# A graph network's setup: the edges' mixing coefficients on GpSimd beside the node index

## The chip, the cores and the metric

The kernel runs on one core of one Trainium2 chip. The metric is device time in microseconds (us) of one launch. The core's engines are named as in the profile: PE (matmul), PEld (its weight loads), DVE (VectorE), ACT (ScalarE), POOL (GpSimd) and SP (SyncE, which only issues DMAs here). Each has an instruction stream of its own; they meet at semaphores.

## The reference

Two layers of a relational graph convolution with 50000 nodes, 50000 edges, 128 features, 8 edge types and 4 basis matrices, then a block of graph attention with a feed-forward network. What the change touches is the first part:

```python
for l in range(2):
    W = einsum('rb,bdf->rdf', w_coe[l], bases[l])   # a matrix per edge type, mixed from 4 bases
    T = einsum('nd,rdf->rnf', h, W)
    msg = T[etype, src] * norm
    agg = segment_sum(msg, dst, N)
    h = relu(batch_norm(agg + h @ self_loop[l]))
...
```

The kernel multiplies each gathered row with the 4 bases of a layer and mixes the 4 results per edge with `w_coe[l, type of the edge, b]`. So each edge needs 2 x 4 coefficients, chosen by its type: the mixing coefficients.

## The kernel before, in words

The edges stand in 400 tiles (`TILES`) of 128 lanes; a per-edge number is a table of 128 partitions by 400 columns. `c.edge` has 17 fields (`FIELDS`) for each edge, next to each other in a partition: the rank of its destination, the 8 mixing coefficients (from field `COE` = 1), and the one-hot of its type (8 fields from `KIND` = 9). The convolutions read it later, four tiles at a time.

The program is a row of phases (`Phase`), each a block with a program for each engine that it uses. `Phase.close` clears the phase's semaphores and has all engines wait for each other (`all_engine_barrier`; its instructions are recorded at lines 111, 112 and 119). So no phase begins before the one ahead of it has ended on every engine. The setup is, in this order: `load_constants`, `arrange_edges`, `sort_edges` (skipped on the chip, as the edges come sorted), `rank_edges`, `weigh_edges`, `fold_embedding`, `find_pairs`; then come the two convolutions with their node updates, the attention, its projection, the feed-forward network and the last normalisation.

- `weigh_edges` (L564) is a phase of its own, all on DVE. L573 writes the one-hot of the types, 128 x 400 x 8, by comparing `typ_f` with `iota`. Then 8 types times 8 coefficients follow, each an instruction over 400 columns: for type 0 a TENSOR_SCALAR (L584, one-hot times weight), for the other seven a SCALAR_TENSOR_TENSOR (L588, one-hot times weight plus what is there), which alternate between the table and 8 spare tiles. Each waits for the one that wrote its operand.
- `fold_embedding` (L592) folds the embedding matrix into the first layer's bases and self loop: one transpose (L608), four matmuls, some 20 short DVE instructions.
- `find_pairs` (L639) builds the node index: for each pair of nodes the row at which the sums of its edges will be found. Its loop has 100 steps (`STEPS`) of four tiles. A step is, on DVE, one TENSOR_TENSOR that writes `hot_p` (L674: `iota` against `place_p`, 128 x 4 x 128) and four TENSOR_SCALAR that write `hot_f` (L678, 128 x 196 each); on PE four matmuls (L659) that add `hot_p` transposed times `hot_f` to one PSUM tile `hist`. There are four buffers (`U`) of each, so that DVE may be four steps ahead of PE. After the loop ten short DVE instructions (L690 to L699) turn `hist` into `pair_i`, `skip` and `some`.

POOL has no part in these phases. It fills a few constants at the start (L242 to L259), and from the first convolution on it issues the indirect DMAs that gather rows by index (L744, L922, L1025), which the profile lists under DMA_INDIRECT on POOL.

Of the kernel before, what the change touches and what calls it, by code (L numbers as in the profile page):

```python
# [13 lines left out]
NODES, EDGES, D, P = 50000, 50000, 128, 128  # L14
TYPES, BASES, LAYERS = 8, 4, 2
# [9 lines left out]
PAIRS = GROUPS * 2  # L25
CARRY = 2
EDGES_T = P - CARRY
TILES = -(-EDGES // (EDGES_T * UT)) * UT
# [9 lines left out]
COE = 1  # L38
KIND = COE + LAYERS * BASES
# [14 lines left out]
def timeline(eng, full, tail, depth, body, unroll=U):  # L54

    total = full + (1 if tail else 0)
    lo = -(-(depth - 1) // unroll) * unroll
    rounds = (full - lo) // unroll  # L60

    def peeled(t):
        def at(s):
            k = t - s
            if 0 <= k < total:
                return Step(unroll, k // unroll, k % unroll, P if k < full else TAIL_P)
        body(at)

    for t in range(lo):
        peeled(t)  # L70
    with eng.Fori(lo // unroll, lo // unroll + rounds) as i:
        for h in range(unroll):
            body(lambda s: Step(unroll, i + (h - s) // unroll, (h - s) % unroll))
    for t in range(lo + unroll * rounds, total + depth - 1):
        peeled(t)
# [40 lines left out]
def start(eng, sems, steps=U, counts=1):  # L116

    for q in sems:
        eng.sem_inc(q, steps * counts)  # L119
# [8 lines left out]
def after(s, back=0):  # L128

    return s.k + (1 - back + s.u)  # L130
# [39 lines left out]
def bc(ap, n):  # L170

    ap = ap.unsqueeze(len(ap.shape))
    return ap.to_broadcast(list(ap.shape[:-1]) + [n])


def mid(ap, n):

    ap = ap.unsqueeze(1)
    return ap.to_broadcast([ap.shape[0], n] + list(ap.shape[2:]))
# [381 lines left out]
    ph.close()  # L561


def weigh_edges(nc, c):  # L564


    ph = Phase(nc, "coe")
    hot_set, chain = ph.sem("hot_set"), ph.sem("chain")
    spare = ph.sb2("spare", [P, TILES], n=LAYERS * BASES)
    with nc.Block() as block:  # L570
        @block.vector
        def _(dve):
            nc.vector.tensor_tensor(c.edge[:, :, KIND:], bc(c.typ_f[:, :], TYPES), mid(c.iota[:, 0:TYPES], TILES), ALU.is_equal)\  # L573
                .then_inc(hot_set, 1)
            dve.wait_ge(hot_set, 1)
            n = LAYERS * BASES
            for r in range(TYPES):
                for l in range(LAYERS):
                    for b in range(BASES):
                        k = l * BASES + b  # L580
                        into = c.edge[:, :, COE + k]
                        w = c.coe[:, l, r * BASES + b:r * BASES + b + 1]
                        if r == 0:
                            nc.vector.tensor_scalar(spare[k][:, :], c.edge[:, :, KIND + r], w, None, ALU.mult).then_inc(chain, 1)  # L584
                            continue
                        dve.wait_ge(chain, (r - 1) * n + k + 1)
                        of, to = (spare[k][:, :], into) if r % 2 else (into, spare[k][:, :])
                        nc.vector.scalar_tensor_tensor(to, c.edge[:, :, KIND + r], w, of, ALU.mult, ALU.add).then_inc(chain, 1)  # L588
    ph.close()


def fold_embedding(nc, c):  # L592


# [41 lines left out]
    ph.close()  # L636


def find_pairs(nc, c):  # L639


    ph = Phase(nc, "find")
    hot_p, hot_f = ph.sb2("hot_p", [P, UT, P], n=U), ph.sb2("hot_f", [P, UT, PAIRS], n=U)
    zeros, hist = ph.sb("zeros", [P, P]), ph.ps("hist", [P, PAIRS])
    packed, row, bits, low, high = (ph.sb(n, [P, PAIRS], I32) for n in ("packed", "row", "bits", "low", "high"))
    none = ph.sb("none", [P, PAIRS])
    hot, binned, zeroed, counted, link = (ph.sem(n) for n in ("hot", "binned", "zeroed", "counted", "link"))
    with nc.Block() as block:
        @block.tensor
        def _(pe):  # L650
            start(pe, (binned,))
            pe.wait_ge(zeroed, 1)
            nc.tensor.matmul(hist[:, :], zeros[:, :], c.iota[:, :], start=True, stop=False)

            def body(at):
                if s := at(0):
                    pe.wait_ge(hot, after(s))
                    for u in range(UT):
                        last = nc.tensor.matmul(hist[:, :], hot_p[s.h][:, u, :], hot_f[s.h][:, u, :],  # L659
                                                start=False, stop=False)  # L660
                    last.then_inc(binned, 1)
            timeline(pe, STEPS, False, 1, body)
            nc.tensor.matmul(hist[:, :], zeros[:, :], c.iota[:, :], start=False, stop=True).then_inc(counted, 1)

        @block.vector
        def _(dve):
            start(dve, (hot,))
            nc.vector.memset(zeros[:, :], 0.0).then_inc(zeroed, 1)

            def body(at):  # L670
                if s := at(0):
                    dve.wait_ge(binned, after(s, U))
                    t = s.k * UT
                    nc.vector.tensor_tensor(hot_p[s.h][:, :, :], mid(c.iota[:, 0:P], UT), bc(c.place_p[:, bass.ds(t, UT)], P),  # L674
                                            ALU.is_equal)
                    for u in range(UT):
                        col = bass.ds(t + u, 1)
                        last = nc.vector.tensor_scalar(hot_f[s.h][:, u, :], c.iota[:, :], c.place_f[:, col], c.first[:, col],  # L678
                                                       ALU.is_equal, ALU.mult)
                    last.then_inc(hot, 1)  # L680
            timeline(dve, STEPS, False, 1, body)
            links = [0]

            def chain(op):

                links[0] += 1
                op.then_inc(link, 1)
                dve.wait_ge(link, links[0])
            dve.wait_ge(counted, 1)
            chain(nc.vector.tensor_copy(packed[:, :], hist[:, :]))  # L690
            chain(nc.vector.tensor_scalar(row[:, :], packed[:, :], 2, None, ALU.logical_shift_right))
            chain(nc.vector.tensor_scalar(bits[:, :], packed[:, :], 3, None, ALU.bitwise_and))
            chain(nc.vector.tensor_scalar(low[:, :], bits[:, :], 1, None, ALU.bitwise_and))
            chain(nc.vector.tensor_scalar(high[:, :], bits[:, :], 1, None, ALU.logical_shift_right))
            chain(nc.vector.tensor_scalar(none[:, :], row[:, :], 0.0, ZROW + 1.0, ALU.is_equal, ALU.mult))
            nc.vector.scalar_tensor_tensor(c.pair_i[:, :], row[:, :], -1.0, none[:, :], ALU.add, ALU.add)
            nc.vector.tensor_scalar(c.skip[:, :], low[:, :], 0.0, None, ALU.is_equal)
            nc.vector.tensor_copy(c.some[:, :, 0], low[:, :])
            nc.vector.tensor_copy(c.some[:, :, 1], high[:, :])  # L699
    ph.close()  # L700
# [947 lines left out]
def build(nc, w, out):  # L1648

    with ExitStack() as ctx:  # L1650
        c = Constants()
# [32 lines left out]
        arrange_edges(nc, c)  # L1684
        sort_edges(nc, c, w["dst"], scratch)
        rank_edges(nc, c)
        weigh_edges(nc, c)
        fold_embedding(nc, c)
        find_pairs(nc, c)
        conv_edges(nc, c, 0, w["x"], sums0, CNT)  # L1690
        update_nodes(nc, c, w["x"], sums0, h1)
# [27 lines left out]
```

## Time and profile before

| | |
|---|---|
| median of 3 runs | 4274.46 us (4268.09 to 4276.26) |
| profiled execution, its own time | 4273.06 us |
| its span, first to last instruction | 4271.3 us |
| granted clock of TensorE, mean | 0.879 of full speed |
| busy, share of the span | PE 77%, DVE 66%, POOL 49%, ACT 42% |
| stretch of `weigh_edges`, 61.47 to 116.12 | 54.65 us |
| stretch of `find_pairs`, 128.29 to 311.73 | 183.44 us |

Times of the trace are counted from the start of the span. "Busy" is the time in which an engine executes an instruction; the time in brackets behind a row is how long the engine stood idle ahead of it, and after the arrow stands what ended that. An instruction's duration, as the profile has it, takes in any time in which it is held up once it has started. A row "x8" is 8 instructions of one kind run together, and instructions overlap a little at their ends.

### The profile page before, as it was taken

Reading aid. Unit: us, or ns where it says so; the run is one execution under the profiler, and the core shown is the slowest. Engines: PE = TensorE matmul, PEld = TensorE weight load, DVE = VectorE, ACT = ScalarE, POOL = GpSimd, SP = SyncE. Lnnn points to the kernel's source line nnn. Section 1 sums busy time; section 2 is a strip of 40 time slices with the busy share of each in tenths; the row PEclk is TensorE's granted clock in tenths of the full one; section 3 lists DMA queues with packets and bytes.
Section 4 is the critical chain, followed back from the end, with each engine's and each line's share of the span. In section 5 each row is a group of like instructions: output and inputs, shape, how many; then the busy total and the mean of one; then the engine's idle time right before and its main releaser. Section 6 shows DMA issues by size and latency. Waiting matters only on the chain. (4 is left out here: it accounts for less than half of the span.)

```text
span 4271.3 us, 76046 instructions
## 1 busy us (share of the span) xinstructions
PE 3299.5 (77%) x13926; PEld 2118.5 (50%) x13997; DVE 2831.6 (66%) x10068; ACT 1814.8 (42%) x5563; POOL 2088.3 (49%) x2203
## 2 busy tenths in 40 slices
PE   0779999888988999966665566566566566799999
PEld 0665555455554555555554344344444444444466
DVE  6987888677776888878885333333333588766677
ACT  0006666533235666656665222222222233344478
POOL 0007777544346777633333777777777555300000
PEclk9999999977678999999998666666666799999999
DMA  1003333356553333378885222222222587644499
GB/s 27 0 3 99 107 106 106 111 173 179 169 174 90 105 104 103 99 244 261 264 261 183 73 82 79 80 81 79 81 81 78 147 230 230 189 152 152 146 357 362
DMA packets 428348, 603.25 MB, mean 141 GB/s; under 512 B 64285, under 2 KB 221728, under 8 KB 428284
## 3 DMA queue, kind: packets, MB, share of 16 engines
q1 hardware_dynamic: 348860, 417.63, 29.7%
q0 software_dynamic: 79424, 185.00, 16.8%
q14 instruction: 52, 0.43, 0.0%
q8 instruction: 12, 0.20, 0.0%
HBM read 366.86 MB, written 235.52 MB: 141 GB/s over the span
## 5 line engine op out<-in xcount | busy, mean ns | idle before, releaser
L823 PE MATMUL conv_mul_ps<-bases,conv_xT 128*128 128x512 f32 x1600 | 826.4, 599 | 1.5 <-ACT conv_xT L807 1.5
L1025 POOL DMA_INDIRECT node_ag<-sums,pair_i x392 | 371.4, 947 | 585.3 <-DVE node_z L1297 256.1
L766 DVE SCALAR_TENSOR_TENSOR conv_part<-conv_mul_ps,conv_edge,conv_part 128x128 f32<-128x128 f32 x1600 | 481.6, 345 | 194.8 <-ACT conv_part L801 193.3
L744 POOL DMA_INDIRECT conv_xg<-in_x,src_i x400 | 386.8, 967 | 430.6 <-PEq L119 308.9
L854 PEld LDWEIGHTS conv_sum_ps<-conv_val,conv_same 128*128 128x128 f32 x1600 | 284.6, 188 | 447.9 <-ACT conv_val L867 329.6
L922 POOL DMA_INDIRECT att_qg<-q,dst_i x400 | 378.9, 947 | 155.6 <-issue 121.7
L744 POOL DMA_INDIRECT conv_xg<-h,src_i x400 | 382.4, 956 | 138.7 <-issue 115.0
L922 POOL DMA_INDIRECT att_xg<-x,src_i x400 | 380.2, 950 | 122.0 <-issue 122.0
L936 DVE COPY att_edge<-edge 128x4 f32 (+1 forms) x100 | 22.0, 221 | 614.5 <-PE att_sum_ps L854 598.2
L801 ACT ACTIVATE conv_part<-conv_mul_ps,conv_edge 128x128 f32<-128x128 f32 x800 | 294.2, 368 | 241.0 <-PE conv_mul_ps L823 240.6
L998 PE MATMUL att_kv_ps<-qkv,att_xT 128*128 128x256 f32 x800 | 371.3, 563 | 0.7 <-ACT att_xT L981 0.7
L854 PE MATMUL att_sum_ps<-att_val,att_same 128*128 128x136 f32 x800 | 271.7, 439 | 93.9 <-ACT att_val L867 93.0
L1007 PE MATMUL att_xT_ps<-ident,att_xg 128*128 128x128 f32 x400 | 94.4, 380 | 321.3 <-DMA att_xg<-x,src_i 321.3
L854 PE MATMUL conv_sum_ps<-conv_val,conv_same 128*128 128x136 f32 (+1 forms) x1600 | 332.8, 290 | 3.5 <-ACT conv_val L867 2.4
L854 PEld LDWEIGHTS att_sum_ps<-att_val,att_same 128*128 128x128 f32 x800 | 193.7, 291 | 239.6 <-ACT att_val L867 177.2
L1057 PEld LDWEIGHTS node_mul_ps<-loop,node_hT 128*128 128x128 f32 x1568 | 234.5, 222 | 108.8 <-issue 104.7
L981 ACT COPY att_xT<-att_xT_ps 128x512 f32<-128x512 f32 x100 | 58.6, 586 | 522.5 <-PE att_xT_ps L1007 522.5
L1025 POOL DMA_INDIRECT proj_ag<-att,pair_i x196 | 186.3, 950 | 172.7 <-DVE proj_o L1390 114.7
L807 ACT COPY conv_xT<-conv_xT_ps 128x512 f32<-128x512 f32 x200 | 117.2, 586 | 360.2 <-PE conv_xT_ps L832 360.2
L1057 PE MATMUL node_mul_ps<-loop,node_hT 128*128 128x128 f32 x1568 | 257.4, 316 | 2.6 <-issue 0.2
L823 PEld LDWEIGHTS conv_mul_ps<-bases,conv_xT 128*128 128x128 f32 x1600 | 244.9, 192 | 13.0 <-issue 4.7
L1007 PEld LDWEIGHTS att_xT_ps<-ident,att_xg 128*128 128x128 f32 x400 | 61.1, 190 | 366.4 <-issue 282.7
(246 smaller groups left out, 7074.3 us busy)
## 6 DMA issues: line engine op xcount, KB each, us to landing
sums<-conv_out SPq DMA_DIRECT2D x100, 272.0 KB, 2.4
att<-att_out SPq DMA_DIRECT2D x100, 272.0 KB, 2.5
sums<-conv_out SPq DMA_DIRECT2D x100, 256.0 KB, 2.4
node_ht<-in_x SPq DMA_DIRECT2D x97, 256.0 KB
h<-node_hs SPq DMA_DIRECT2D x97, 256.0 KB, 2.5
node_ht<-h SPq DMA_DIRECT2D x97, 256.0 KB
node_xt<-in_x SPq DMA_DIRECT2D x97, 256.0 KB, 2.8
x<-node_x SPq DMA_DIRECT2D x97, 256.0 KB, 3.3
```

Of the source, the lines that this page charges most:

```text
L744: pool.indirect_dma_start(out=xg[s.h][:, u, :], out_offset=None, in_=nodes, in_offset=bass.IndirectOffsetOnAxis(ap=c.src_i[:, t:t + 1], ax ...
L766: nc.vector.scalar_tensor_tensor(into, mul_ps[u][:, b, :], edge4[s.h][:, u, at_coe + b:at_coe + b + 1], part[:, u, b - 1, :], ALU.mult, AL ...
L801: nc.scalar.activation(part[:, u, 0, :], mul_ps[u][:, 0, :], ACT.Copy, scale=edge4[s.h][:, u, at_coe:at_coe + 1])\
L807: nc.scalar.copy(slot(xT, s)[:, :, :], xT_ps[:, :, :]).then_inc(xT_set, 1)
L823: nc.tensor.matmul(mul_ps[u][:, :, :].rearrange("p b d -> p (b d)"), slot(xT, s)[:, u, :], basis, start=True, stop=True).then_inc(mul, 1)
L854: nc.tensor.matmul(sum_ps[:, PLACE[u], 0:width], same[s.h][:, u, :], slot(val, s)[:, u, :], start=True, stop=True)\
L922: pool.indirect_dma_start(out=into[s.h][:, u, :], out_offset=None, in_=rows, in_offset=bass.IndirectOffsetOnAxis(ap=idx[:, t:t + 1], axis=0))\
L981: nc.scalar.copy(slot(xT, s)[:, :, :], xT_ps[:, :, :]).then_inc(xT_set, 1)
L998: kv = nc.tensor.matmul(slot(kv_ps, s)[:, u, :], slot(xT, s)[:, u, :], c.qkv[:, D:], start=True, stop=True)
L1007: last = nc.tensor.transpose(xT_ps[:, v, :], xg[s.h][:, v, :], c.ident[:, :])
L1025: pool.indirect_dma_start(out=pair, out_offset=None, in_=table, in_offset=bass.IndirectOffsetOnAxis(ap=idx, axis=0)).then_inc(gathered[s.h ...
L1057: last = nc.tensor.matmul(ps[0:s.p, j, :], hT[:, j * s.p:(j + 1) * s.p], c.loop[:, layer, :], start=False, stop=j == JN - 1)
```

## The change

`weigh_edges` is no phase any more. DVE writes the one-hot of the types at the head of its program in `find_pairs`, and POOL, in the same phase, works out the coefficients from it, all 8 of an edge at once: for each type one product (one-hot, spread over the 8 coefficients, times the weights, spread over the 400 tiles), and from the second type on one sum into the table. That is 8 products and 7 sums of 128 x 3200, where DVE had 64 instructions of 128 x 400. POOL waits for the one-hot (`hot_set`), and each of its instructions waits for the one before (`coe_link`).

```diff
-def weigh_edges(nc, c):
-    ph = Phase(nc, "coe")
...
-        @block.vector
-        def _(dve):
-            nc.vector.tensor_tensor(c.edge[:, :, KIND:], bc(c.typ_f[:, :], TYPES), mid(c.iota[:, 0:TYPES], TILES), ALU.is_equal)\
-                .then_inc(hot_set, 1)
...
+def weigh_edges(nc, c, pool, spare, hot_set, coe_link):
+    pool.wait_ge(hot_set, 1)
+    acc = c.edge[:, :, COE:KIND].rearrange("p t (l b) -> p t l b", b=BASES)
+    for r in range(TYPES):
+        hot = bc(bc(c.edge[:, :, KIND + r], LAYERS), BASES)
+        w = mid(c.coe[:, :, r * BASES:(r + 1) * BASES], TILES)
+        if r == 0:
+            pool.tensor_tensor(acc, hot, w, ALU.mult).then_inc(coe_link, 1)
+            continue
+        pool.wait_ge(coe_link, 2 * r - 1)
+        pool.tensor_tensor(spare[:, :, :, :], hot, w, ALU.mult).then_inc(coe_link, 1)
+        pool.wait_ge(coe_link, 2 * r)
+        pool.tensor_tensor(acc, acc, spare[:, :, :, :], ALU.add).then_inc(coe_link, 1)
...
 def find_pairs(nc, c):
...
+        @block.gpsimd
+        def _(pool):
+            weigh_edges(nc, c, pool, spare, hot_set, coe_link)
+
...
             start(dve, (hot,))
+            nc.vector.tensor_tensor(c.edge[:, :, KIND:], bc(c.typ_f[:, :], TYPES), mid(c.iota[:, 0:TYPES], TILES), ALU.is_equal)\
+                .then_inc(hot_set, 1)
             nc.vector.memset(zeros[:, :], 0.0).then_inc(zeroed, 1)
...
         rank_edges(nc, c)
-        weigh_edges(nc, c)
         fold_embedding(nc, c)
```

The order of the instructions, first DVE before, from the end of `rank_edges` to the first instruction of `fold_embedding`'s program (names are the tiles written and read; `coe_spare` are the spare tiles):

```order
L550 TENSOR_TENSOR first<-first,rank_pt 128x400
L503 UNCONDITIONAL_BRANCH
L571 UNCONDITIONAL_BRANCH
L573 TENSOR_TENSOR edge<-typ_f,iota 128x400x8
L584 TENSOR_SCALAR coe_spare<-edge,coe 128x400 x8
L588 SCALAR_TENSOR_TENSOR edge<-edge,coe,coe_spare 128x400 x8
L588 SCALAR_TENSOR_TENSOR coe_spare<-edge,coe 128x400 x8
...
L570 UNCONDITIONAL_BRANCH
L615 UNCONDITIONAL_BRANCH
```

DVE after the change, from the last instruction of `fold_embedding` to the first step of `find_pairs`' loop:

```order
L350 CAST shift<-fold_rest 1x512
L575 UNCONDITIONAL_BRANCH
L660 UNCONDITIONAL_BRANCH
L663 TENSOR_TENSOR edge<-typ_f,iota 128x400x8
L665 MEMSET find_zeros 128x128
L71 UNCONDITIONAL_BRANCH
L71 ISA
L671 ISA
L671 TENSOR_TENSOR find_hot_p<-iota,place_p 128x512
```

DVE's 64 coefficient instructions and the barrier behind them are gone, and the one-hot (L573, now L663) stands ahead of the node index's loop. POOL before, between its part of the sort and its first gather, and after it:

```order
L410 UNCONDITIONAL_BRANCH
L111 ISA x5
L737 UNCONDITIONAL_BRANCH
L744 DMA conv_xg<-in_x,src_i 128x128 x400
L736 UNCONDITIONAL_BRANCH
```

POOL after the change, at the same place (a product and a sum alternate, 7 times in all):

```order
L410 UNCONDITIONAL_BRANCH
L111 ISA x3
L640 UNCONDITIONAL_BRANCH
L620 TENSOR_TENSOR edge<-edge,coe 128x400x8
L623 TENSOR_TENSOR find_spare<-edge,coe 128x3200
L625 TENSOR_TENSOR edge<-edge,find_spare 128x400x8
...
L639 UNCONDITIONAL_BRANCH
L111 ISA
L734 UNCONDITIONAL_BRANCH
L741 DMA conv_xg<-in_x,src_i 128x128 x400
```

POOL's 15 instructions stand in the program of `find_pairs`, ahead of that phase's closing barrier and of the first gather.

## Rows read from the trace of the kernel before

**Rows 1.** The page, busy time, share of the span and instructions by engine

```profile
PE 3299.5 (77%) x13926; PEld 2118.5 (50%) x13997; DVE 2831.6 (66%) x10068; ACT 1814.8 (42%) x5563; POOL 2088.3 (49%) x2203
```

**Rows 2.** Stretches of `weigh_edges` and `find_pairs`: busy us (instructions) of each engine

```profile
core 0: us, PE busy (x) PEld busy (x) DVE busy (x) ACT busy (x) POOL busy (x), PEclk, DMA share, GB/s
...
61.47:116.12 54.65, 0.00 (x0) 0.03 (x1) 53.89 (x65) 0.00 (x0) 0.00 (x0) 1.00 0.00 0
...
128.29:311.73 183.44, 161.98 (x804) 133.23 (x804) 179.82 (x512) 0.00 (x0) 0.00 (x0) 1.00 0.00 0
```

**Rows 3.** Groups by form, 61 to 116 us: busy us, mean ns | idle before

```profile
L588 DVE SCALAR_TENSOR_TENSOR edge<-edge,coe,coe_spare 128x400 f32<-128x400 f32 x32 | 26.8, 911 | 0.0
L588 DVE SCALAR_TENSOR_TENSOR coe_spare<-edge,coe 128x400 f32<-128x400 f32 x24 | 20.2, 911 | 0.0
L584 DVE TENSOR_SCALAR coe_spare<-edge,coe 128x400 f32<-128x400 f32 x8 | 3.9, 565 | 0.0
```

**Rows 4.** Timeline, edges of `weigh_edges`: start us, us, instruction [idle before <-releaser]

```profile
59.61 0.57 DVE L550 TENSOR_TENSOR first<-first,rank_pt 128x400 f32<-128x400 f32 x1
61.47 3.49 DVE L573 TENSOR_TENSOR edge<-typ_f,iota 128x3200 f32<-128x3200 f32 x1 [1.29 <-PEq L112]
64.99 1.53 DVE L584 TENSOR_SCALAR coe_spare<-edge,coe 128x400 f32<-128x400 f32 x3
...
108.70 6.70 DVE L588 SCALAR_TENSOR_TENSOR edge<-edge,coe,coe_spare 128x400 f32<-128x400 f32 x8
...
116.12 0.45 PE L608 MATMUL fold_emb_ps<-ident,w_emb 128*128 128x128 f32 x1 [59.02 <-PEq L112]
```

**Rows 5.** Timeline, first, first loop, last loop and last DVE instruction of `find_pairs`

```profile
128.29 0.17 DVE L668 MEMSET find_zeros<- 128x128 f32 x1 [0.90 <-PEq L112]
...
128.57 0.69 DVE L674 TENSOR_TENSOR find_hot_p<-iota,place_p 128x512 f32<-128x512 f32 x1
...
303.81 0.68 DVE L674 TENSOR_TENSOR find_hot_p<-iota,place_p 128x512 f32<-128x512 f32 x1
...
310.19 0.26 DVE L699 CAST some<-find_high 128x196 f32<-128x196 int32 x1
```

**Rows 6.** Groups by form, 128 to 311 us, the loop of `find_pairs`

```profile
L659 PE MATMUL find_hist<-find_hot_f,find_hot_p 128*128 128x196 f32 x800 | 160.6, 346 | 17.2 <-DVE find_hot_f L678 17.2
...
L678 DVE TENSOR_SCALAR find_hot_f<-iota,place_f,first 128x196 f32<-128x196 f32 x400 | 125.3, 377 | 0.0
L674 DVE TENSOR_TENSOR find_hot_p<-iota,place_p 128x512 f32<-128x512 f32 x100 | 68.5, 685 | 0.1
```

**Rows 7.** Timeline of POOL alone, constants at the start

```profile
1.10 0.20 POOL L244 MEMSET lower<- 128x128 f32 x1
1.54 0.29 POOL L247 TENSOR_SCALAR_AFFINE_SELECT ident<-ident 128x128 f32<-128x128 f32 x1 [0.24 <-POOL lower L244]
...
2.05 0.28 POOL L251 IOTA iota_i<- 128x196 int32 x1
2.29 0.46 POOL L252 IOTA tile_i<- 128x400 int32 x1
```

**Rows 8.** First convolution's timeline; then gathers of line 744, ns min/median/max

```profile
332.51 0.68 DVE L845 TENSOR_TENSOR conv_same<-iota,conv_edge 128x512 f32<-128x512 f32 x1
...
332.71 1.30 POOL L744 DMA_INDIRECT conv_xg<-in_x,src_i  x1 [0.30 <-issue]
...
L744 POOL DMA_INDIRECT conv_xg<-h,src_i x400: 943/947/1414, 1299.8 to 1802.9; - x134
```

**Rows 9.** Projection's timeline, and its end without gathers; then line 1382, ns min/median/max

```profile
3499.46 0.95 POOL L1025 DMA_INDIRECT proj_ag<-att,pair_i  x1 [1.31 <-DVE proj_o L1390]
...
3499.99 0.42 DVE L1382 TENSOR_SCALAR proj_den<-proj_ag 128x32 f32<-128x32 f32 x1
...
3701.22 0.18 DVE L1382 TENSOR_SCALAR proj_den<-proj_ag 84x32 f32<-84x32 f32 x1
...
L1382 DVE TENSOR_SCALAR proj_den<-proj_ag x98: 178/417/428, 3365.4 to 3701.2; 128x32 f32<-128x32 f32 x97, 84x32 f32<-84x32 f32 x1
```

More of the change, by code:

```diff
@@ L561, in rank_edges @@
     ph.close()
-def weigh_edges(nc, c):
-    ph = Phase(nc, "coe")
-    hot_set, chain = ph.sem("hot_set"), ph.sem("chain")
-    spare = ph.sb2("spare", [P, TILES], n=LAYERS * BASES)
-    with nc.Block() as block:
-        @block.vector
-        def _(dve):
-            nc.vector.tensor_tensor(c.edge[:, :, KIND:], bc(c.typ_f[:, :], TYPES), mid(c.iota[:, 0:TYPES], TILES), ALU.is_equal)\
-                .then_inc(hot_set, 1)
[L575 to L589, printed above, removed]
 def fold_embedding(nc, c):
@@ L645, in find_pairs @@
     packed, row, bits, low, high = (ph.sb(n, [P, PAIRS], I32) for n in ("packed", "row", "bits", "low", "high"))
-    none = ph.sb("none", [P, PAIRS])
-    hot, binned, zeroed, counted, link = (ph.sem(n) for n in ("hot", "binned", "zeroed", "counted", "link"))
+    none, spare = ph.sb("none", [P, PAIRS]), ph.sb("spare", [P, TILES, LAYERS, BASES])
+    hot, binned, zeroed, counted, link = (
+        ph.sem(n) for n in ("hot", "binned", "zeroed", "counted", "link"))
+    hot_set, coe_link = ph.sem("hot_set"), ph.sem("coe_link")
     with nc.Block() as block:
+        @block.gpsimd
+        def _(pool):
+            weigh_edges(nc, c, pool, spare, hot_set, coe_link)
         @block.tensor
```

## The prediction

> **What bounds the kernel now.** I read the page first: no engine is busy over the whole span, VectorE (DVE) 66%, GpSimd (POOL) 49% [rows 1]. Such shares say little about a change in the setup, so I went to the table of stretches. It shows two stretches of the setup that are DVE's alone. In the first, the stage that the change removes, DVE is busy 53.89 of 54.65 us and POOL not at all. In the second, the node index, DVE is busy 179.82 of 183.44 us, and POOL again does nothing [rows 2]. The groups of the first stretch say what fills it: 56 SCALAR_TENSOR_TENSOR of 0.911 us and 8 TENSOR_SCALAR of 0.565 us [rows 3]. The timeline gives its edges: the stage before ends at 59.61 + 0.57 = 60.18, the first instruction starts at 61.47, the last ends at 108.70 + 6.70 = 115.40, and the next stage's first matmul starts at 116.12 [rows 4]. All stages here are strung together by barriers, so a stage's length goes straight into the span.
>
> In the node index the question is who ends last. PE waits 17.2 us for DVE's hot_f, while DVE waits 0.1 us at most before its groups [rows 6]: DVE sets the pace. A step of the loop is one TENSOR_TENSOR of 0.685 us (hot_p; iota and place_p, both in SBUF) and four TENSOR_SCALAR [rows 6]. The 100 steps start from 128.57 to 303.81 [rows 5], so one takes (303.81 - 128.57) / 99 = 1.770 us and the loop 177.0 us. Whatever holds DVE there lengthens the program by as much.
>
> **What goes.** The coefficient stage with its barrier. Before, 60.18 to 116.12 lies between the ends of its neighbours; afterwards only the 116.12 - 115.40 = 0.72 us that the fold stage's first matmul needs after a barrier. So 55.94 - 0.72 = **-55.2 us**. All of it was on the path: no other engine worked [rows 2].
>
> **What moves on DVE.** The one-hot of the types, 3.49 us, goes to the head of the node index. The next instruction started 64.99 - 61.47 = 3.52 us after it [rows 4], and the loop, which DVE bounds, starts later by that: **+3.5 us**. Up to here -51.7 us. No DMA is added, removed or moved, and no queue is passed: SP has nothing here, and POOL's first gather still stands behind the barrier that ends the node index.
>
> **What is added on POOL.** 15 TENSOR_TENSOR (8 products, 7 sums) of 3200 elements a partition, each waiting for the one before. The trace has no such operation on POOL, so I bound its duration D. POOL's IOTA, which reads nothing, takes 0.28 us for 196 columns and 0.46 for 400: 0.85 ns an element and 0.1 us fixed, or 2.8 us for 3200. That is the lower end. AFFINE_SELECT, which reads one tensor and writes one, takes 0.29 us for 128 columns, 2.25 ns an element with its fixed part spread over them [rows 7]: 7.2 us for 3200. Two operands fetched one after the other at the IOTA's pace would be 5.6 us, and each at the AFFINE_SELECT's full rate 14.4, the upper end. I take **D = 7.2 us**, because AFFINE_SELECT is the nearest row (it reads and computes) and this operation has a tensor more to read. The Trainium skill, GPSIMD Engine Reference, section 3.1, gives 4497 ns for a tensor_tensor of 2048 fp32; scaled to 3200 that is an estimate of 7.0 us, and by it the sum below would end at 4312 in place of 4315. No run here shows it yet.
>
> **Does POOL's work lie beside DVE's?** Were the two independent, it would: 15 x (7.2 + 0.24) = 112 us, where 0.24 is the pause that POOL showed between an instruction and one waiting for it (1.30 to 1.54) [rows 7], against 182 us of node index (128.29 to 310.45) [rows 5]. Cover would last until D = 11.9 us. But the trace shows the two engines holding each other up:
> - POOL waits for DVE. The comparison of ranks in the first convolution is of hot_p's shape (TENSOR_TENSOR, 128x512, both operands in SBUF). At 332.51 it runs 0.68 us, to 333.19. The gather that POOL starts at 332.71 takes 1.30 us, not the median 0.947, and ends 0.82 us after DVE's instruction. Gathers reach 1.41 us there [rows 8].
> - DVE waits for POOL. The TENSOR_SCALAR on den takes 0.18 us at 3701.22, when the last gather is long done, and 0.417 in the median. The one at 3499.99 ends at 3500.41, just where the gather of 3499.46 ends (+ 0.95) [rows 9].
>
> So each can hold the other to the end of its instruction. The rows do not show a POOL instruction with two operands against a DVE one with two. The Trainium skill, SBUF — State Buffer, section "Who interferes with whom", states that case: a DVE instruction with two SBUF inputs and a GpSimd instruction that reads SBUF exclude each other, and the one that issues first keeps the shared pair until it ends. Both pairs of rows agree with it, and by it this change would cost time.
>
> I take it that hot_p and POOL's 15 instructions exclude each other as the rows show. Then they alternate. While POOL computes, DVE finishes the four TENSOR_SCALAR of its step (they read one tensor) and stands at the next hot_p. When POOL's instruction ends, its successor needs 0.24 us to see that; the waiting hot_p goes first, 0.69 us; then POOL starts the next. One round is D + 0.69 = 7.89 us and lets one DVE step through. Behind the waiting hot_p are queued all of DVE's later hot_f, and PE waits for those. 15 rounds take 118.4 us, the other 85 steps 85 x 1.77 = 150.5 us: 268.8 us where there were 177.0, **+91.8 us**.
>
> **The sum.** -55.2 + 3.5 + 91.8 = **+40 us**. Against the profiled execution's 4273.06 us that is 4313; the median of the runs shown lies 1.4 us above it, so I forecast **4315 us**, slower by 0.9%. By the bounds: D = 2.8 gives -26 (4249), 5.6 gives +16 (4291), 14.4 gives +148 (4423). The sign turns at 15 x (D + 0.69) + 150.5 - 177.0 = 51.7, D = 4.5 us. As the likeliest case's own range I take D from 5.6 to 10.8 (halfway between 7.2 and the upper end): 4291 to 4369. Should the four TENSOR_SCALAR be held as well, about 15 of DVE's instructions, three steps, pass in the 118 us: 118.4 + 97 x 1.77 - 177.0 = +113, or 4336, within that range.
>
> **Rivals.**
> - *Hidden.* POOL's reads and hot_p do not exclude each other over whole instructions, since a gather fetches only its list of indices and shows nothing of a long stream. For it: POOL is idle through the node index, and D may reach 11.9 us. Against it: rows 8 and 9. Time: 4274.5 - 51.7 = 4222.8, faster by 1.2%. It holds where an instruction on POOL lets DVE in between its elements. Chance 0.15.
> - *Shared or short.* They share the path by turns and hot_p takes twice its 0.69 us while POOL runs: 112 us hold 112 / 2.46 = 45 steps, which lose 31 us; net -21, 4254. Or they exclude each other but D is near the IOTA's end, 2.8 us: 4249. For the second: AFFINE_SELECT on a few columns is mostly fixed cost. Against both: the holds in the rows are whole, and two operands need more than one. Chance 0.12.
> - *POOL ends last.* With D near 14.4 it takes 226 us with the rounds, still shorter than the loop that it stretches; the time would be up to 4423. Nothing in the trace is as slow. Chance 0.08 for over 4369.
> - *It doesn't do what it says.* The order of the built program speaks against it: POOL's 15 instructions stand in the node index's program, and DVE's 64 are gone.
>
> **How the numbers follow.** This kernel's runs tell 0.2%, some 9 us, from no change. Exclusion with D over 4.8 us: slower, 0.68 in all (0.56 in its own range, 0.08 above it, 0.04 below). D between 4.2 and 4.8 or a mixture that cancels: 0.05. Hidden, shared or short: faster, 0.27. The range must reach down to the hidden case, as leaving it out with the top would leave out 0.23; it goes from 4220 to 4370 and leaves out about one in ten.
>
> **What would show it.** Right: the fold stage starts at about 61 us; POOL has 15 TENSOR_TENSOR of around 7 us each, with some 0.7 us from one's end to the next's start; some 15 of the 100 hot_p take 6 us and more (or DVE stands before them), the rest 0.685; hot_f stays at 0.377; the node index takes about 279 us in place of 183; everything behind it is as before, shifted. Wrong: all hot_p at 0.685 with POOL busy beside them (hidden), hot_p near 1.4 us (shared), or a D under 4.5 us. If the time came out beyond 4370, D or a hold on hot_f would be the step that failed.

## The result, and the profile after

The change makes the kernel slower: 4306.63 us median (4300.35 to 4310.32) against 4271.27 for the kernel before, ratio 1.0081 with a 95% interval of 1.0062 to 1.0101. That is 35 us; the forecast was 40. The profiled execution took 4308.98 us, its span is 4307.2, 35.9 more than before.

The stretch of `find_pairs` first, one-hot and POOL's work included (us, then busy time and instructions of each engine, granted clock, DMA):

```profile
core 0: us, PE busy (x) PEld busy (x) DVE busy (x) ACT busy (x) POOL busy (x), PEclk, DMA share, GB/s
...
72.94:352.90 279.96, 165.89 (x804) 136.07 (x804) 276.43 (x513) 0.00 (x0) 98.86 (x15) 0.80 0.00 0
```

It answers to the second line of [rows 2]: 280 us in place of 183, and DVE is still busy nearly all of it, on one instruction more. So DVE's instructions became longer. The granted clock of TensorE is 0.80 there in the mean, where it was 1.00: 0.50, the lower of its two levels (1.2 GHz), from 72.94 to 176.50, when PE mostly waits, and 0.99 from there to 350. That is not the cause, as PE's matmul is hardly longer in the mean (351 ns, 346 before) and PE waits for DVE. Which of DVE's instructions it is, the groups say (busy us, mean ns | idle before):

```profile
L675 DVE TENSOR_SCALAR find_hot_f<-iota,place_f,first 128x196 f32<-128x196 f32 x400 | 217.7, 602 | 0.0
L654 PE MATMUL find_hist<-find_hot_f,find_hot_p 128*128 128x196 f32 x800 | 164.5, 351 | 106.2 <-DVE find_hot_f L675 106.1
...
L671 DVE TENSOR_TENSOR find_hot_p<-iota,place_p 128x512 f32<-128x512 f32 x100 | 67.7, 677 | 0.0
L625 POOL TENSOR_TENSOR edge<-edge,find_spare 128x3200 f32<-128x3200 f32 x7 | 48.6, 6946 | 0.6
L623 POOL TENSOR_TENSOR find_spare<-edge,coe 128x3200 f32<-128x3200 f32 x7 | 43.6, 6224 | 0.5
```

Against [rows 6], hot_p is as it was (677 ns, 685 before), and the 400 hot_f have gone from 125.3 to 217.7 us. It is hot_f, not hot_p, that stands held here. PE's wait for it has risen from 17.2 to 106.2 us. The timeline shows how (start, us):

```profile
59.45 0.57 DVE L550 TENSOR_TENSOR first<-first,rank_pt 128x400 f32<-128x400 f32 x1
...
61.31 0.45 PE L580 MATMUL fold_emb_ps<-ident,w_emb 128*128 128x128 f32 x1 [4.37 <-PEq L112]
...
72.94 3.49 DVE L663 TENSOR_TENSOR edge<-typ_f,iota 128x3200 f32<-128x3200 f32 x1 [0.85 <-PEq L112]
...
76.49 0.63 DVE L671 TENSOR_TENSOR find_hot_p<-iota,place_p 128x512 f32<-128x512 f32 x1
76.52 6.68 POOL L620 TENSOR_TENSOR edge<-edge,coe 128x3200 f32<-128x3200 f32 x1 [73.20 <-DVE edge L663]
...
77.03 25.69 DVE L675 TENSOR_SCALAR find_hot_f<-iota,place_f,first 128x196 f32<-128x196 f32 x4
...
96.35 6.38 DVE L675 TENSOR_SCALAR find_hot_f<-iota,place_f,first 128x196 f32<-128x196 f32 x1
96.39 6.22 POOL L623 TENSOR_TENSOR find_spare<-edge,coe 128x3200 f32<-128x3200 f32 x1
102.65 0.68 DVE L671 TENSOR_TENSOR find_hot_p<-iota,place_p 128x512 f32<-128x512 f32 x1
102.69 7.24 POOL L625 TENSOR_TENSOR edge<-edge,find_spare 128x3200 f32<-128x3200 f32 x1
...
103.25 6.80 DVE L675 TENSOR_SCALAR find_hot_f<-iota,place_f,first 128x196 f32<-128x196 f32 x1
...
169.75 6.73 POOL L625 TENSOR_TENSOR edge<-edge,find_spare 128x3200 f32<-128x3200 f32 x1
...
344.90 0.67 DVE L671 TENSOR_TENSOR find_hot_p<-iota,place_p 128x512 f32<-128x512 f32 x1
```

The first four hot_f take 25.69 us together, one for each POOL instruction. The one at 96.35 ends at 102.73, 0.12 us after POOL's product (96.39 + 6.22 = 102.61). Then a hot_p gets ahead of POOL at 102.65, and it is POOL's sum that comes out longer, 7.24 us where one that met no hot_p takes 6.73. So in the 100 us of POOL's work (76.52 to 176.48) DVE gets 15 hot_f and 4 hot_p through, less than four steps, where alone it would have done 56. Once POOL is done the steps take 1.77 us again, to the last at 344.90.

### The profile page after: what moved, and what is told of

Its sections match the earlier page's. It is cut to its first block and busy times, and to the rows that moved or that the text cites. A ratio compares the mean times of both kernels' runs of the same rounds, so it can differ in the third digit from the quotient of the medians.

```text
span 4307.2 us, 76044 instructions
## 1 busy us (share of the span) xinstructions
PE 3309.3 (77%) x13997; PEld 2123.0 (49%) x13997; DVE 2872.5 (67%) x10004; ACT 1811.5 (42%) x5563; POOL 2182.5 (51%) x2218
## 5 line engine op out<-in xcount | busy, mean ns | idle before, releaser
L654 PE MATMUL find_hist<-find_hot_f,find_hot_p 128*128 128x196 f32 x800 | 164.5, 351 | 106.2 <-DVE find_hot_f L675 106.1
```

## The experiments

Three questions: does POOL hold DVE, or DVE also slow POOL; which property of a DVE instruction makes it be held; and what does the change bring if nothing is held. "The ramp" is the tile `iota` of column numbers that both hot_p and hot_f compare with. Ratios are to the kernel before on the same chip. What "theory A" and "theory B" stand for is said anew in each expectation.

**hot_f from PSUM.**

```diff
+            nc.vector.tensor_copy(iota_ps[:, :], c.iota[:, :]).then_inc(iota_set, 1)
+            dve.wait_ge(iota_set, 1)
...
-                        last = nc.vector.tensor_scalar(hot_f[s.h][:, u, :], c.iota[:, :], c.place_f[:, col], c.first[:, col],
+                        last = nc.vector.tensor_scalar(hot_f[s.h][:, u, :], iota_ps[:, :], c.place_f[:, col], c.first[:, col],
```

> The changed kernel, but the four hot_f instructions of a step read the ramp of column numbers (iota) from a copy in PSUM; hot_p still reads two SBUF tensors. Theory A (POOL's instructions hold DVE's one-tensor SBUF-to-SBUF hot_f, and hot_p is not held in mid-flight): no DVE instruction over 1 us, the index loop near the 177 us of before plus what reading PSUM costs (nothing to 0.1 us for each of 400, so up to 40 us): 4220 to 4260 us. Theory B (as forecast, hot_p with two SBUF tensors is held too): now 15 hot_p of some 6 us, one step in each round, loop about 15 x 7.2 + 85 x 1.77 = 258 us: about 4301 us and more by the cost of PSUM.

4322.99 us, ratio 1.0137 (1.012 to 1.0154). Theory A is wrong about hot_p. The timeline:

```profile
76.58 6.23 POOL L620 TENSOR_TENSOR edge<-edge,coe 128x3200 f32<-128x3200 f32 x1 [73.27 <-DVE edge L664]
77.27 6.09 DVE L674 TENSOR_TENSOR find_hot_p<-iota,place_p 128x512 f32<-128x512 f32 x1 [0.36 <-DVE find_iota_ps L667]
82.89 6.55 POOL L623 TENSOR_TENSOR find_spare<-edge,coe 128x3200 f32<-128x3200 f32 x1
83.28 1.64 DVE L678 TENSOR_SCALAR find_hot_f<-find_iota_ps,place_f,first 128x196 f32<-128x196 f32 x4
84.84 5.15 DVE L674 TENSOR_TENSOR find_hot_p<-iota,place_p 128x512 f32<-128x512 f32 x1
```

Theory B holds. Now hot_p is held, from 77.27 to 83.36, 0.55 us past the end of POOL's product, and the four hot_f run unhindered (1.64 us) while POOL works on its next. That is the round of the forecast: 15 of them take 102.8 us (76.58 to 179.36) and let one step through each; the other 85 steps take 2.16 us, as hot_f from PSUM takes 0.39 us from start to start where it took 0.292. With steps of 1.77 the loop would have been 102.8 + 150.5 = 253 us by these numbers (an estimate), shorter than the 270 of the changed kernel.

**hot_p from PSUM**, the other half of the same edit, hot_f reading SBUF.

> The changed kernel, but hot_p reads the ramp from PSUM and hot_f stays in SBUF. Theory A and theory B alike: hot_f is held 15 times by 6 to 7 us as in the changed kernel, 4300 to 4315 us; POOL's sums that met a hot_p are no longer 0.5 us longer (all 6.73). If hot_p were what costs the time, it would come down to about 4225.

4313.21 us, ratio 1.0108 (1.0088 to 1.0128). The groups:

```profile
L678 DVE TENSOR_SCALAR find_hot_f<-iota,place_f,first 128x196 f32<-128x196 f32 x400 | 219.3, 641 | 0.0
L674 DVE TENSOR_TENSOR find_hot_p<-find_iota_ps,place_p 128x512 f32<-128x512 f32 x100 | 72.2, 722 | 0.4 <-DVE find_iota_ps L667 0.4
L625 POOL TENSOR_TENSOR edge<-edge,find_spare 128x3200 f32<-128x3200 f32 x7 | 47.1, 6732 | 0.5
```

hot_f is held as in the changed kernel (the longest takes 6.89 us). POOL's sums are all 6.73 us: a hot_p with one operand in PSUM no longer holds POOL either, as both theories had it. hot_p was not what cost the time in the changed kernel; hot_f stood in its way.

**Both from PSUM**, the two edits together.

> The changed kernel, but hot_p and hot_f both read the ramp from PSUM. Theories A and B: nothing is held, POOL's 15 instructions take 6.2 to 6.7 us beside DVE, 4220 us plus the cost of PSUM for 500 instructions (up to 50 us). Theory C (POOL slows any DVE instruction that touches SBUF, writing included): still 15 held instructions, about 4305 us.

4258.83 us, ratio 0.9982 (0.9972 to 0.9991). The groups:

```profile
L678 DVE TENSOR_SCALAR find_hot_f<-find_iota_ps,place_f,first 128x196 f32<-128x196 f32 x400 | 164.5, 477 | 0.0
L674 DVE TENSOR_TENSOR find_hot_p<-find_iota_ps,place_p 128x512 f32<-128x512 f32 x100 | 68.5, 685 | 0.4 <-DVE find_iota_ps L667 0.4
L623 POOL TENSOR_TENSOR find_spare<-edge,coe 128x3200 f32<-128x3200 f32 x7 | 43.6, 6231 | 0.5
```

No instruction is held, on either engine (the longest hot_f takes 0.48 us, the longest hot_p 0.69), though both write SBUF all the time: theory C is out. The gain is small because every step pays 0.39 us for the slower hot_f, 39 us of the 52. By the trace the first convolution starts 12.7 us earlier than before, at 299.05.

**POOL alone**, the 15 instructions in a phase of their own:

```diff
         rank_edges(nc, c)
+        weigh_alone(nc, c)
...
-            weigh_edges(nc, c, pool, spare, hot_set, coe_link)
```

> POOL's 15 instructions in a phase of their own with DVE idle (the one-hot ahead of them), and the node index as before the change. If DVE's instructions do not slow POOL's but are only held by them: POOL's products 6.22 and sums 6.73 us as beside DVE, 15 of them in 98 us, phase about 103 us in place of 54.65: about 4320 us, that is 13 us or so over the changed kernel, which lets 3.75 steps of the loop (7 us) and a barrier less pass. If they are slowed: under 6 us each, 4300 us or less.

4321.73 us, ratio 1.0128 (1.0107 to 1.0149). From the timeline:

```profile
65.17 6.23 POOL L637 TENSOR_TENSOR edge<-edge,coe 128x3200 f32<-128x3200 f32 x1 [61.85 <-DVEq L616]
71.48 6.22 POOL L640 TENSOR_TENSOR coe_spare<-edge,coe 128x3200 f32<-128x3200 f32 x1
77.78 6.72 POOL L642 TENSOR_TENSOR edge<-edge,coe_spare 128x3200 f32<-128x3200 f32 x1
```

POOL takes alone what it takes beside DVE, 6.22 and 6.72 us. What the two lose beside each other is lost on DVE. And the changed kernel overlaps next to nothing: with POOL and DVE in turn the first convolution starts at 359.62, only 6.8 us later than there (352.81). The two runs' times, 15 us above the changed kernel's, lie 14 us apart and say less.

**hot_f with gaps.** What is it in hot_f, one tensor read and one written, that makes it wait? From PSUM it takes 0.39 us from start to start, from SBUF 0.292. The 98 ns between are what DVE needs for about half of the 196 columns (the one-hot's 3200 take 3.49 us, 1.09 ns each [rows 4]). So from SBUF it may run at double pace: two columns in the time of one. This kernel leaves both ends in SBUF, and has hot_f write 7 runs of 28 columns with a gap after each; hot_p reads from PSUM.

```diff
-    hot_f = ph.sb2("hot_f", [P, UT, PAIRS], n=U)
+    hot_f = ph.sb2("hot_f", [P, UT, 7, PAIRS // 7 + 1], n=U)
...
+                        last = nc.vector.tensor_scalar(hot_f[s.h][:, u, :, 0:PAIRS // 7], c.iota[:, :].rearrange("p (a b) -> p a b", a=7), c.place_f[:, col], c.first[:, col],
```

> The changed kernel with hot_p reading the ramp from PSUM (so that it is not held) and hot_f reading it from SBUF as before, but writing its 196 columns as 7 runs of 28 with a gap of one column after each. Theory A1 (hot_f is held because it runs at double pace, which takes DVE's second path into SBUF): if the gaps put it back to single pace (0.39 us from start to start as from PSUM, not 0.292), no instruction is held and the kernel takes about 4259 us as with both in PSUM. Theory A2 (any DVE instruction that reads a tensor from SBUF is held): 15 hot_f of 5 to 7 us at whatever pace, about 4313 us, or 4340 if the pace is single. If the gaps leave it at 0.292 us, the run tells nothing new: 4313 us and 15 held.

4250.27 us, ratio 0.997 (0.9946 to 0.9994). Line 678, ns as least, median, most:

```profile
L678 DVE TENSOR_SCALAR find_hot_f<-iota,place_f,first x400: 461/491/502, 78.5 to 291.2; 128x196 f32<-128x196 f32 x134
```

The gaps slow it (0.385 us from start to start), and none is held (the longest takes 0.502 us), though it reads and writes SBUF. That is theory A1: it is the double pace that POOL excludes, not the reading of SBUF; both edits that took the pace away, PSUM and the gaps, took the hold away with it. The Trainium skill, VectorE: DVE Perf Modes, section "Mode 2×_2P — use both read ports for one tensor", says that an instruction with one tensor, source and destination in SBUF, reads through both of DVE's ports if the outermost dimensions of the two are even or equal. The run agrees if the source, whose 7 runs lie end to end, counts as one run of 196 columns against 7 runs written; no run here shows how it counts. The Trainium skill, SBUF — State Buffer, section "Who interferes with whom", lists tensor_scalar among what can run in that mode and contend with GpSimd; that hot_f is held at the double pace and not at the single one agrees with it.

**POOL's work in pieces**, 120 instructions over 50 tiles in place of 15 over 400:

```diff
+    PIECE, done = 50, 0
+    for at in range(0, TILES, PIECE):
+        t = slice(at, at + PIECE)
+        acc = c.edge[:, t, COE:KIND].rearrange("p t (l b) -> p t l b", b=BASES)
...
```

> The changed kernel with each of POOL's 15 instructions cut into 8 over 50 tiles (400 elements a partition), the same work in 120 instructions. Theory A (the hold lasts to the end of one POOL instruction, and DVE gets one hot_f through per POOL instruction): a piece takes 6.2/8 to 6.7/8 = 0.8 us and some fixed part, 0.9 with the pause; a step of the loop passes in about 4 pieces and the 0.5 us that hot_p costs POOL, 3.9 us or so; POOL is done after about 120 us and 30 steps, in place of 100 us and 3.75; the loop takes 120 + 70 x 1.77 = 244 us in place of 270, the kernel some 25 us less than the changed one: about 4280 us, longest hot_f about 1 us. Theory B (POOL takes a share of DVE's time however its work is cut): no change, about 4305 us.

4300.06 us, ratio 1.0079 (1.0064 to 1.0093): no gain over the changed kernel (1.0081) that can be told. By the time alone that is theory B. The timeline decides for theory A, as each hold is as long as one instruction:

```profile
80.51 1.09 DVE L681 TENSOR_SCALAR find_hot_f<-iota,place_f,first 128x196 f32<-128x196 f32 x1
80.55 0.94 POOL L628 TENSOR_TENSOR find_spare<-edge,coe 128x400 f32<-128x400 f32 x1
81.52 0.68 DVE L677 TENSOR_TENSOR find_hot_p<-iota,place_p 128x512 f32<-128x512 f32 x1
81.56 1.51 POOL L630 TENSOR_TENSOR edge<-edge,find_spare 128x400 f32<-128x400 f32 x1
```

The held hot_f takes 1.09 us, and 30 steps pass while POOL works. But theory A's size was off: a piece takes 0.94 to 1.00 us, not 0.8 (by 0.94 for 400 and 6.22 for 3200, an estimate of 0.18 us of each product is fixed). A step passes in 140 / 30 = 4.7 us, not 3.9, the 0.5 us that its hot_p costs POOL included. POOL takes 140 us in place of 100, and the loop comes to 140 + 70 x 1.77 = 264 us in place of 270.

**PSUM only while POOL works**, the first 48 steps:

```diff
+            for lo, hi, ramp in ((0, BESIDE, iota_ps), (BESIDE, STEPS // U, c.iota)):
+                with dve.Fori(lo, hi) as i:
+                    for h in range(U):
+                        body(Step(U, i, h), ramp)
```

> The changed kernel with the ramp read from PSUM in the first 48 of 100 steps, in which POOL works, and from SBUF in the other 52. Theory A (exclusion through DVE's second SBUF path, and nothing else): no instruction is held; the first 48 steps take 2.16 us as they did with PSUM throughout, the others 1.77; so -51.7 + 48 x 0.39 + 0.7 for the copy = -32 us against before: about 4234 us. If PSUM steps leave something else behind: 4250 or more.

4236.02 us, ratio 0.9928 (0.9912 to 0.9944), as theory A expected (about 4234).

```profile
L681 DVE TENSOR_SCALAR find_hot_f<-find_iota_ps,place_f,first 128x196 f32<-128x196 f32 x192 | 78.3, 462 | 0.0
L681 DVE TENSOR_SCALAR find_hot_f<-iota,place_f,first 128x196 f32<-128x196 f32 x208 | 64.5, 365 | 0.0
```

**The coefficients on PE**, with ACT for the copies. POOL only spreads the weights in the phase ahead, and does nothing while the node index's loop runs:

```diff
+                    if s.h == 0:
+                        pe.wait_ge(kind_set, s.i + 1)
+                        nc.tensor.transpose(kindT_ps[:, :], kind1[:, :, :].rearrange("p t r -> p (t r)"), c.ident[:, :])\
+                            .then_inc(kind_turned, 1)
+                    if s.h == 2:
...
+                        nc.tensor.matmul(coe_ps[:, :, :].rearrange("p t k -> p (t k)"), kindT[:, :],
+                                         c.wide[:, :, :].rearrange("p t k -> p (t k)"), start=True, stop=True).then_inc(coe_mul, 1)
```

> The coefficients without POOL or DVE in the loop: POOL spreads the weights to a block diagonal of 128 x 128 in the phase ahead (15 instructions over 128 elements), and in each of the 25 rounds of the node index PE transposes the one-hot of 16 tiles and multiplies it with that, ACT copying in and out. DVE keeps the one-hot and its loop on SBUF. If PE's 0.17 us of idle time per step (0.7 per round) holds one transpose and one matmul of 128 columns (some 0.5 us with their weight loads) and ACT is free: -51.7 us and a few for the first round and for DVE held in the phase ahead: 4215 to 4225 us. If PE becomes the bound of the loop (its waits on ACT): 25 x 1 us more, about 4240.

4216.48 us, ratio 0.9881 (0.9865 to 0.9897), the fastest of all:

```profile
L687 PE MATMUL find_hist<-find_hot_f,find_hot_p 128*128 128x196 f32 x800 | 159.9, 343 | 10.5 <-DVE find_hot_f L708 8.9
...
L708 DVE TENSOR_SCALAR find_hot_f<-iota,place_f,first 128x196 f32<-128x196 f32 x400 | 124.4, 369 | 0.0
...
L683 PE MATMUL find_coe_ps<-wide,find_kindT 128*128 128x128 f32 x50 | 9.6, 274 | 0.0
```

DVE's loop is what it was (hot_f 369 ns, 377 before), and PE takes the extra matmuls out of its wait for DVE: 10.5 us are left of 17.2 [rows 6]. It gains the whole 52 us that the change was worth had nothing been held.

## Why the prediction was right, and where not

The range, the sign and nearly the size held, by the mechanism named: POOL's instructions and DVE's exclude each other over whole instructions, and DVE loses more than the stage removed. Which of DVE's instructions are held was wrong, and that the size came out so near is luck.

- *The stage removed, -55.2 us.* From the end of `rank_edges` to the fold's first matmul it was 55.94 us and is 61.31 - 60.02 = 1.29: -54.65. The pause after a barrier was 1.29 us, not 0.72. Right but for half a microsecond.
- *The one-hot, +3.5 us.* 3.49 us, and the next DVE instruction 3.47 after it. Right.
- *The loop, +91.8 us.* It takes 344.90 + 1.77 - 76.49 = 270.2 us, +93.2. Nearly exact, and yet made of two terms that were both wrong and cancel by luck. The 279 us forecast for the node index (279.96 measured) came out by the same luck. The round was taken as 7.2 + 0.69 us; POOL's products took 6.22 us, its sums 6.73, and the pause 0.07, so 15 instructions took 100 us, not 118 (-18). And the rounds were to let 15 steps through; 3.75 passed, and 11.25 x 1.77 = 20 us more were left to do (+20).
- *The step that failed* is "While POOL computes, DVE finishes the four TENSOR_SCALAR of its step (they read one tensor)". hot_f reads one tensor, but at double pace, and that is held too: 15 hot_f passed in POOL's 100 us, where the text let 60 through. The prediction's own rows spoke against the step. In [rows 9] the instruction that waits for POOL is a TENSOR_SCALAR on one tensor (den); so that pair of rows is no case of two SBUF inputs, as the prediction reads it where it says that both pairs agree with the Trainium skill. The text gave the price of a held hot_f, 4336 us, as a side case; with the right D (100 + 96.25 x 1.77 = 270 us of loop) it is the case that happened. Among its signs was that hot_f stays at 0.377 us; the mean is 0.602. By the time alone the miss could not be seen, as the shorter D kept it in the range. The signs looked for in hot_p (15 of 6 us and more) were therefore absent; with hot_f moved to PSUM they came out, one step in each round.
- *D.* 7.2 us was taken, 6.22 and 6.73 measured. The figure of the Trainium skill, GPSIMD Engine Reference, section 3.1, scaled to an estimate of 7.0 us, is 4 to 13% above what the runs show.
- *Hidden* falls for this kernel, but its price was right: 52 us is what the version on PE gains. *Shared or short* falls: a held hot_f stands to the end of POOL's instruction (102.73 and 102.61), POOL's times do not change beside DVE, and D is 6.2 to 6.7 us, not 2.8. *POOL ends last* falls with the same D.
- *Behind the setup* the first convolution starts 352.81 - 311.73 = 41.1 us later, and the end 35.9: 5 us come back in stages that are as before. The runs of one kernel spread over 10 us, so nothing is made of it.

Left open: which of the two goes first when they start within 0.04 us of each other. hot_p did when it started that much ahead of POOL (102.65 and 102.69); hot_f did not (96.35 and 96.39). So the sentence of the Trainium skill that the prediction cites, by which the one that issues first keeps the path, does not fit hot_f by the profile's start times. No run here shows why.

## What to carry to other kernels

In these runs GpSimd's tensor_tensor on SBUF lay beside VectorE's work only where VectorE's instructions neither read two tensors from SBUF nor ran at double pace from SBUF to SBUF; otherwise the two took turns, instruction by instruction, and VectorE's short instructions mostly waited for a long one. Before moving work, look in the trace for instructions of both engines that end together, and check an instruction's pace, not only its operands. TensorE and ScalarE had the room here, and a source in PSUM, or a destination whose shape broke the double pace, freed VectorE at a price that can be read off (0.1 us for each hot_f).

## What the runs showed of the hardware that was not expected

A one-tensor instruction, 0.37 us long, was stretched to 6.4 us by a GpSimd instruction that started 0.04 us after it (96.35 and 96.39). And GpSimd was not slowed by what it held up: 6.22 and 6.72 us with VectorE idle, 6.22 and 6.73 beside it; only a hot_p that got ahead cost it 0.3 to 0.5 us.
